# A one-hot comparison whose constant row is read from PSUM instead of SBUF, in a graph network kernel

## The chip, the cores and the metric

The kernel runs on one core of a Trainium2 chip. The core has five engines that run side by side and wait for each other through semaphores: PE (TensorE, matrix products), DVE (VectorE), ACT (ScalarE), POOL (GpSimd) and SP (SyncE, which here only issues transfers). SBUF is the large on-chip memory that all of them use, PSUM the small one of eight banks into which TensorE writes. The metric is the device time of one execution in microseconds (us), lower is better; the kernel's time is the median of several executions.

## The reference

Two graph network layers over 12,500 nodes with 128 features and 400,000 edges, sorted by destination node:

```
h = relu(layernorm(x));  feats = h @ W
alp[e] = table[type[e]] + table[type[swapped e]]
x = x + segment_sum(feats[src] * alp, dst) + bias
h = relu(layernorm(x))
agg = segment_sum(edge_attr, src) / max(count(src), 1)       # 96 features an edge
h' = relu([h, agg] @ W1 + b1) @ W2 + b2;  h' = h' * sigmoid(h' @ Wa + ba)
x = x + relu([h, h'] @ W3 + b3) @ W4 + b4
```

The two segment sums are the work: one by `dst` over rows of `feats`, one by `src` over rows of `edge_attr`.

## The kernel before

Edges come in 125 superblocks of 3200 edges, that is 25 tiles of 128 edges; five tiles make a group (`q`), five groups a superblock (`s`). A segment sum is made on TensorE: for a tile of 128 edges DVE builds a one-hot matrix that has a 1 where an edge's node number, taken relative to the start of a window of 128 nodes, equals the column's number; a product of the edges' rows with this matrix adds each row to its node's column.

The program first sorts the edges by source node (up to about 543 us), and then goes through two phases.

**Phase one** sums `edge_attr` by source. For each tile POOL issues one indirect gather of 128 rows of 96 numbers into `ring` (L458), with row numbers that it takes from `idx_b` in SBUF. For each group:

- ACT copies five columns of ids into `idx_b` (`indices_b`, L676) as soon as TensorE has finished the same group of the superblock before, so POOL may run up to 25 gathers ahead.
- DVE builds the group's five one-hots in one instruction (`onehots_b`, L916): it compares `iota_f`, the row 0 to 127 repeated five times, with `rel_all`, the edges' relative node numbers, each repeated 128 times. Both are in SBUF. 640 columns come out.
- DVE runs five lookups of the edge type in the table (`lookups`, L890; they serve the other layer), and a small part of the layer norm of 100 nodes (`norm`).
- TensorE adds the five tiles' products in a bank of PSUM, 2, 3 or 4 (`windows_b`, L509), waiting for the landing of each tile.
- DVE adds that bank to `accb` in SBUF (`flush_b`, L923), and goes on to the next group's one-hot.

In the same phase TensorE makes `feats` through banks 5 and 6, and SP writes them out.

**Phase two** gathers rows of `feats` (L470) and sums them by destination, with one-hots scaled by `alp` (L935), and runs the dense layers of the second network for superblocks that are complete (L953 and L966 read sums out of bank 0, L976 multiplies `z2` and `att`, both in SBUF). It uses bank 1 for `z1`.

The order on each engine is the program's order; nothing is planned. Before phase one ACT copies 25 transposed blocks out of banks 0 to 3 (L670). Bank 1 is not used from then until phase two on the path that these inputs take (the branch for other inputs, with `general` set, doesn't run).

Of the kernel before, what the change touches and what calls it, by code (L numbers as in the profile page):

```python
# [58 lines left out]
def gnn_program(nc, x, src, dst, edge_attr_96, edge_type_201, L0_gnn_weight, L0_gnn_alpha, L0_gnn_bias,  # L59
# [3 lines left out]
    ALU, ACT, AX = mybir.AluOpType, mybir.ActivationFunctionType, mybir.AxisListType  # L63
# [7 lines left out]
    P = 128  # L71
    J = 25
# [6 lines left out]
    W = 128  # L79
# [10 lines left out]
    G = Q  # L90
# [13 lines left out]
    with ctx:  # L104
        def sb(name, shape, dt=fp32):
            return ctx.enter_context(nc.sbuf_tensor(name, shape, dt))

        def sem(name):
            return ctx.enter_context(nc.semaphore(name))
# [8 lines left out]
        iota_f = sb("iota_f", [P, WG])  # L118
# [57 lines left out]
        onehot_b = [onehot[:, c * Q * P:(c + 1) * Q * P].rearrange("p (g n) -> p g n", n=P) for c in range(3)]  # L176
        onehot_a = onehot[:, 0:Q * WG].rearrange("p (k n) -> p k n", n=WG)
        OB = [0, 1, 0, 1, 2]
# [36 lines left out]
        bank = [ctx.enter_context(nc.psum_tensor(f"bank{k}", [P, 512], fp32)) for k in range(8)]  # L215
# [8 lines left out]
        s_const = sem("s_const")  # L224
# [13 lines left out]
        s_ktc = sem("s_ktc")  # L238
# [7 lines left out]
        s_general = sem("s_general")  # L246
        s_idxb = sem("s_idxb")
        s_ohb = sem("s_ohb")
        s_bmm = sem("s_bmm")
        s_bflush = sem("s_bflush")  # L250
        s_type = sem("s_type")
# [64 lines left out]
        for steps, lo, length, at, b in SORTS:  # L316
            for p, k in steps:
                STAGES.append((k, *merge_stage(p, k, lo, lo + length), at - lo, b))
                b = 1 - b
            SORT_END.append((len(STAGES), b))  # L320
        assert [b for _, b in SORT_END] == [0, 0, 1, 0]
        ALONE = [0]
        for k, lower, alone, at, b in STAGES:
# [297 lines left out]
        def _(act):  # L621
# [78 lines left out]
            def net(t, between=lambda q: None):  # L700
# [28 lines left out]
                nc.scalar.activation(yT[:, :], bank[6][:, 0:TN], ACT.Identity, bias=b4[:, :]).then_inc(s_yT, 1)  # L729
                between(4)  # L730

            act.wait_ge(s_ids, 1)
            for q in range(NQ):
                indices_b(0, q, first=True)
# [41 lines left out]
        def _(dve):  # L776
# [102 lines left out]
            dve.wait_ge(s_over, 9)  # L879
            nc.vector.tensor_scalar(general[:, :], worst1[:, :], 0.0, None, ALU.is_gt).then_inc(s_general, 1)  # L880
            dve.wait_ge(s_types, 16)

            def lookups(s, q):
                if q == 0:
                    nc.vector.tensor_copy(type_f[:, :], type_all[:, ds(s * J, J)]).then_inc(s_type, 1)
                    dve.wait_ge(s_type, s + 1)
                dve.wait_ge(s_look, NQ * s + q + 1)
                for k in range(Q):
                    j = q * Q + k
                    last = nc.vector.scalar_tensor_tensor(junk[:, k, :], iota_f[:, 0:R1], type_f[:, j:j + 1],  # L890
                                                          alpha_row[:, :], ALU.is_equal, ALU.mult,
                                                          accum_out=v_t[:, j:j + 1])
                last.then_inc(s_look, 1)
# [19 lines left out]

            def onehots_b(s, q):
                dve.wait_ge(s_bmm, NQ * s + FREE[q])
                nc.vector.tensor_tensor(onehot_b[OB[q]], iota_f[:, 0:W].unsqueeze(1).to_broadcast([P, G, W]),  # L916
                                        rel_all[:, ds(s * J + q * Q, Q)].unsqueeze(2).to_broadcast([P, G, W]),
                                        ALU.is_equal).then_inc(s_ohb, 1)

# [146 lines left out]
            with dve.Else():  # L1066
                with dve.Fori(0, NS) as s:
                    for q in range(NQ):
                        onehots_b(s, q)
                        lookups(s, q)  # L1070
                        norm(s, q)
                        flush_b(s, q)
                zero_acc()
                with dve.Fori(0, LAG) as s:
                    superblock(s, False)
                with dve.Fori(LAG, NS) as s:
                    superblock(s, True)
                with dve.Fori(NS - LAG, NS) as t:
                    for part in range(5):
                        net(t, part, s_flush, NS)  # L1080
# [22 lines left out]
```

## Time and profile before

| what | us |
|---|---|
| median of 3 executions | 8716.52 (8708.72 to 8743.65) |
| the profiled execution | 8719.62 |
| its span, first to last instruction | 8717.8 |

The profile is one execution recorded by the hardware profiler. A row of the timeline gives the start in us from the start of the span, the duration, the engine, the line of the kernel, the operation, and what it writes and reads; in square brackets stand the engine's idle time just before it and what ended that. "Issue" is idle time in which the engine waited for nothing that the profile shows. Busy times of POOL are less exact than those of other engines. TensorE's granted clock was 0.588 of full speed over the span.

### The profile page before, as it was taken

The numbers are of one execution on the slowest core, as the hardware profiler recorded it, in microseconds if no ns is written. First come the engines' busy times: TensorE is split into PE (matmuls) and PEld (weight loads), VectorE is DVE, ScalarE is ACT, GpSimd is POOL, SyncE is SP. The second block draws the span as 40 slices with busy tenths as digits, with TensorE's granted clock in tenths as the row PEclk, the third lists the DMA queues.
The fourth block names the chain that finished last, engine by engine and source line by source line (L and its number), as shares of the span: only waits on it lengthen the run. The fifth ranks groups of instructions, "written<-read, shape, count | busy, mean of one in ns | idle before, by whom it ended". The sixth has DMA issues, their size and how long they took to land.

```text
span 8717.8 us, 86261 instructions
## 1 busy us (share of the span) xinstructions
PE 4926.4 (57%) x18027; PEld 3460.9 (40%) x18027; DVE 3796.3 (44%) x13962; ACT 1700.2 (20%) x4220; POOL 6220.8 (71%) x6264
## 2 busy tenths in 40 slices
PE   0025555555555555555555666666666666666666
PEld 0013333333333333333333555555555555555555
DVE  9874444444444444444444333333333333333332
ACT  2111111111111111111110222222222222222222
POOL 0037777777777777777777777777777777777776
PEclk9975555555555555555555666666666666666666
DMA  3012221122222212221122222222222222222221
GB/s 35 15 26 40 40 40 40 40 40 40 40 40 40 40 40 40 40 40 40 40 40 49 55 56 56 56 56 56 56 56 56 56 56 56 56 56 56 56 56 46
DMA packets 311909, 400.39 MB, mean 46 GB/s; under 512 B 156882, under 2 KB 211383, under 8 KB 311638
## 3 DMA queue, kind: packets, MB, share of 16 engines
q0 software_dynamic: 200000, 358.80, 18.2%
q1 hardware_dynamic: 108880, 40.19, 2.4%
q10 hardware_dynamic: 3008, 1.19, 0.1%
q14 instruction: 17, 0.14, 0.0%
q8 instruction: 4, 0.07, 0.0%
HBM read 382.05 MB, written 16.00 MB: 46 GB/s over the span
## 4 chain that ended last, share of the span: by engine, by line
POOL 64%; issue 25%; DVE 5%; DMA 3%; PE 2%; POOLq 1%; ACT 1%; DVEq 0%; SPq 0%; ACTq 0%
POOL ring L458 35%; POOL ring L470 29%; DVE acc L821 3%; DMA ring<-feats_d,idx_a 1%; DVE acc L820 1%; PE bank L520 1%; DMA ring<-in_edge_attr,idx_b 1%; DVE onehot L935 0%; DMA acc<-in_src 0%; PE bank L557 0%; POOLq L454 0%; POOLq L452 0%; POOLq L466 0%; DMA keys_d<-acc 0%; PE bank L509 0%
## 5 line engine op out<-in xcount | busy, mean ns | idle before, releaser
L458 POOL DMA_INDIRECT ring<-in_edge_attr,idx_b x3125 | 3253.6, 1041 | 1497.1 <-issue 947.1
L470 POOL DMA_INDIRECT ring<-feats_d,idx_a x3125 | 2959.3, 947 | 955.4 <-issue 936.5
L509 PE MATMUL bank<-onehot,ring 128*97 128x128 f32 x6250 | 2135.3, 465 | 1900.3 <-DMA ring<-in_edge_attr,idx_b 1182.3
L509 PEld LDWEIGHTS bank<-onehot,ring 128*97 128x97 f32 x6250 | 1259.3, 263 | 2776.1 <-DMA ring<-in_edge_attr,idx_b 1839.6
L520 PE MATMUL bank<-onehot,ring 128*128 128x128 f32 x6250 | 1757.2, 418 | 891.5 <-DMA ring<-feats_d,idx_a 451.5
L520 PEld LDWEIGHTS bank<-onehot,ring 128*128 128x128 f32 x6250 | 1314.2, 285 | 1304.4 <-DVE onehot L935 897.9
L935 DVE TENSOR_SCALAR onehot<-iota_f,rel_t,alp_t 128x128 f32<-128x128 f32 x3125 | 1000.8, 360 | 1273.2 <-PE bank L520 1220.1
L890 DVE SCALAR_TENSOR_TENSOR junk<-iota_f,type_f,alpha_row 128x201 bf16<-128x201 f32 x3125 | 1140.3, 425 | 15.4
L923 DVE TENSOR_TENSOR accb<-accb,bank 97x128 f32 x625 | 179.8, 288 | 2138.4 <-PE bank L509 2138.3
L916 DVE TENSOR_TENSOR onehot<-iota_f,acc 128x640 f32<-128x640 f32 x625 | 518.6, 830 | 46.7 <-issue 46.7
L676 ACT ACTIVATE idx_b<-acc 128x5 int32 (+1 forms) x625 | 129.2, 207 | 1998.2 <-PE bank L509 1994.5
L941 DVE TENSOR_TENSOR acc<-acc,bank 128x128 f32 x125 | 36.1, 289 | 862.1 <-PE bank L520 862.1
L488 PE MATMUL bank<-ident,acc 125*128 125x125 f32 x25 | 6.1, 399 | 543.7 <-DVE acc L821 543.7
L676 ACT ACT_TABLE_LOAD x124 | 159.1, 1283 | 775.1 <-PE bank L509 775.1
L697 ACT ACTIVATE idx_a<-src_all 128x5 int32 (+1 forms) x625 | 128.6, 206 | 920.7 <-PE bank L520 913.8
L697 ACT ACT_TABLE_LOAD x122 | 156.5, 1283 | 737.6 <-PE bank L520 737.6
L820 DVE TENSOR_TENSOR acc<-acc 125x1152 f32<-125x1152 f32 (+37 forms) x215 | 242.9, 1130 | 34.5 <-DMA acc<-keys_d 20.3
L890 DVE DVE_READ_ACCUMULATOR junk<-iota_f,type_f,alpha_row 128x1 f32 x3125 | 253.5, 81 | 0.0
L821 DVE TENSOR_TENSOR acc<-acc 125x1152 f32<-125x1152 f32 (+37 forms) x215 | 241.9, 1125 | 0.0
L976 DVE TENSOR_TENSOR h<-z,att 128x200 f32<-128x200 f32 x125 | 46.2, 369 | 415.1 <-ACT att L722 415.1
L488 PEld LDWEIGHTS bank<-ident,acc 125*128 125x128 f32 x25 | 4.1, 172 | 545.4 <-issue 543.7
L537 PE MATMUL bank<-hT,w1x 128*128 128x100 f32 x500 | 173.1, 449 | 60.1 <-ACT aT L710 60.1
(114 smaller groups left out, 4137.2 us busy)
## 6 DMA issues: line engine op xcount, KB each, us to landing
ring<-in_edge_attr,idx_b POOLq DMA_INDIRECT x3125, 2.6
ring<-feats_d,idx_a POOLq DMA_INDIRECT x3125, 2.5
x_t<-in_x SPq DMA_DIRECT2D x250, 50.0 KB
feats_d<-f_t SPq DMA_DIRECT2D x125, 50.0 KB
out<-y_t SPq DMA_DIRECT2D x125, 50.0 KB
vswap_d<-v_all SPq DMA_DIRECT2D x123, 12.5 KB
acc<-in_src SPq DMA_DIRECT2D x1, 1562.5 KB
keys_d<-acc SPq DMA_DIRECT2D x1, 1562.5 KB
```

Of the source, the lines that this page charges most:

```text
L458: gp.indirect_dma_start(ring[:, j, 0:FE], None, edge_attr_96[:, :], bass.IndirectOffsetOnAxis(ap=idx_b[:, j:j + 1], axis=0)).then_inc(s_ga ...
L470: gp.indirect_dma_start(ring[:, j, :], None, feats_d[:, :], bass.IndirectOffsetOnAxis(ap=idx_a[:, j:j + 1], axis=0)).then_inc(s_gath[j], 16)
L509: last = nc.tensor.matmul(bank[2 + OB[q]][0:FC, 0:W], ring[:, j, 0:FC], onehot_b[OB[q]][:, k, :], start=k == 0, stop=k == Q - 1)
L520: nc.tensor.matmul(bank[4][:, 0:W], ring[:, j, :], onehot_a[:, k, 0:W], start=j == 0, stop=j == J - 1).then_inc(s_mm, 1)
L676: nc.scalar.activation(idx_b[:, q * Q:(q + 1) * Q], id_all[:, ds(s * J + q * Q, Q)], ACT.Copy).then_inc(s_idxb, 1)
L697: nc.scalar.activation(idx_a[:, q * Q:(q + 1) * Q], src_all[:, ds(s * J + q * Q, Q)], ACT.Copy).then_inc(s_idxa, 1)
L820: nc.vector.tensor_tensor(places(1 - b, at + start, dims), below, above, ALU.min)
L821: last = nc.vector.tensor_tensor(places(1 - b, at + start + k, dims), below, above, ALU.max)
L890: last = nc.vector.scalar_tensor_tensor(junk[:, k, :], iota_f[:, 0:R1], type_f[:, j:j + 1], alpha_row[:, :], ALU.is_equal, ALU.mult, accum ...
L916: nc.vector.tensor_tensor(onehot_b[OB[q]], iota_f[:, 0:W].unsqueeze(1).to_broadcast([P, G, W]), rel_all[:, ds(s * J + q * Q, Q)].unsqueeze ...
L923: nc.vector.tensor_tensor(accb[0:FC, at], accb[0:FC, at], bank[2 + OB[q]][0:FC, 0:W], ALU.add).then_inc(s_bflush, 1)
L935: nc.vector.tensor_scalar(onehot_a[:, k, 0:W], iota_f[:, 0:W], rel_t[:, j:j + 1], alp_t[:, j:j + 1], ALU.is_equal, ALU.mult).then_inc(s_oh, 1)
```

## The change

ACT writes the row 0 to 127 once into bank 1 of PSUM, behind the copies of the transposed blocks, and DVE's one-hot of phase one reads that row from there instead of from `iota_f` in SBUF. The other input, `rel_all`, and the output stay in SBUF. DVE waits once for the new copy, before the first group.

```diff
+        s_iota = sem("s_iota")
...
+            act.wait_ge(s_const, 5)
+            act.wait_ge(s_ktc, J)
+            nc.scalar.activation(bank[1][:, 0:W], iota_f[:, 0:W], ACT.Copy).then_inc(s_iota, 1)
             act.wait_ge(s_ids, 1)
             for q in range(NQ):
                 indices_b(0, q, first=True)
...
             dve.wait_ge(s_types, 16)
+            dve.wait_ge(s_iota, 1)
...
             def onehots_b(s, q):
                 dve.wait_ge(s_bmm, NQ * s + FREE[q])
-                nc.vector.tensor_tensor(onehot_b[OB[q]], iota_f[:, 0:W].unsqueeze(1).to_broadcast([P, G, W]),
+                nc.vector.tensor_tensor(onehot_b[OB[q]], bank[1][:, 0:W].unsqueeze(1).to_broadcast([P, G, W]),
                                         rel_all[:, ds(s * J + q * Q, Q)].unsqueeze(2).to_broadcast([P, G, W]),
                                         ALU.is_equal).then_inc(s_ohb, 1)
```

## Rows read from the trace of the kernel before

**Rows 1.** The page's chain that ended last: shares of the span by engine.
```profile
POOL 64%; issue 25%; DVE 5%; DMA 3%; PE 2%; POOLq 1%; ACT 1%; DVEq 0%; SPq 0%; ACTq 0%
```

**Rows 2.** The page's costliest groups: busy us, mean ns, idle before and its releaser.
```profile
L458 POOL DMA_INDIRECT ring<-in_edge_attr,idx_b x3125 | 3253.6, 1041 | 1497.1 <-issue 947.1
L470 POOL DMA_INDIRECT ring<-feats_d,idx_a x3125 | 2959.3, 947 | 955.4 <-issue 936.5
```

**Rows 3.** Line L458: ns min/median/max; idle before it until (us, times).
```profile
L458 POOL DMA_INDIRECT ring<-in_edge_attr,idx_b x3125: 940/944/3018, 553.7 to 4758.4; - x196
...
  ACT idx_b L676: 549.9, 17
```

**Rows 4.** Line L509 (PE and its loads): what it waited for (us, times).
```profile
  DMA ring<-in_edge_attr,idx_b: 3021.9, 3673
```

**Rows 5.** Stretches: busy us (count) of PE, PEld, DVE, ACT, POOL; clock, DMA.
```profile
577.00:4760.00 4183.00, 2246.16 (x6613) 1327.18 (x6613) 1922.84 (x8358) 560.09 (x1366) 3234.82 (x3110) 0.50 0.20 40
4762.00:8674.00 3912.00, 2646.49 (x11288) 2108.60 (x11288) 1350.67 (x5099) 1019.55 (x2470) 2959.20 (x3125) 0.63 0.22 56
```

**Rows 6.** Timeline of one group in phase one, DVE and POOL.
```profile
2499.73 0.82 DVE L916 TENSOR_TENSOR onehot<-iota_f,acc 128x640 f32<-128x640 f32 x1
2499.83 1.54 POOL L458 DMA_INDIRECT ring<-in_edge_attr,idx_b  x1 [0.30 <-issue]
...
2500.47 0.43 DVE L890 SCALAR_TENSOR_TENSOR junk<-iota_f,type_f,alpha_row 128x201 bf16<-128x201 f32 x1
...
2501.51 0.42 DVE L890 SCALAR_TENSOR_TENSOR junk<-iota_f,type_f,alpha_row 128x201 bf16<-128x201 f32 x1
2501.67 1.08 POOL L458 DMA_INDIRECT ring<-in_edge_attr,idx_b  x1 [0.30 <-issue]
```

**Rows 7.** Timeline: first and last gathers that lie behind a L890, and a L916.
```profile
574.59 0.97 POOL L458 DMA_INDIRECT ring<-in_edge_attr,idx_b  x1 [0.30 <-issue]
...
577.11 1.30 POOL L458 DMA_INDIRECT ring<-in_edge_attr,idx_b  x1 [0.30 <-issue]
...
4755.24 1.49 POOL L458 DMA_INDIRECT ring<-in_edge_attr,idx_b  x1 [0.30 <-issue]
...
4757.04 1.08 POOL L458 DMA_INDIRECT ring<-in_edge_attr,idx_b  x1 [0.30 <-issue]
```

**Rows 8.** Timeline of phase two: L976 and a gather.
```profile
5820.52 0.37 DVE L976 TENSOR_TENSOR h<-z,att 128x200 f32<-128x200 f32 x1 [3.27 <-ACT att L722]
5820.66 1.04 POOL L470 DMA_INDIRECT ring<-feats_d,idx_a  x1 [0.30 <-issue]
```

**Rows 9.** Timeline: first and last gathers that start inside L923.
```profile
599.82 0.29 DVE L923 TENSOR_TENSOR accb<-accb,bank 97x128 f32 x1 [2.17 <-PE bank L509]
599.97 0.94 POOL L458 DMA_INDIRECT ring<-in_edge_attr,idx_b  x1 [0.31 <-issue]
...
4735.43 0.29 DVE L923 TENSOR_TENSOR accb<-accb,bank 97x128 f32 x1 [2.17 <-PE bank L509]
4735.58 0.94 POOL L458 DMA_INDIRECT ring<-in_edge_attr,idx_b  x1 [0.30 <-issue]
```

**Rows 10.** DVE's groups by shape: busy us, mean ns, idle before.
```profile
L923 DVE TENSOR_TENSOR accb<-accb,bank 97x128 f32 x625 | 179.8, 288 | 2138.4 <-PE bank L509 2138.3
...
L953 DVE TENSOR_TENSOR x_t<-bank,x_t 100x128 f32<-100x128 f32 x125 | 36.5, 292 | 13.3 <-PE bank L527 1.6
...
L820 DVE TENSOR_TENSOR acc<-acc 125x128 f32<-125x128 f32 x11 | 3.1, 283 | 0.0
```

**Rows 11.** Timeline at the start of phase one: two one-hots in a row.
```profile
580.47 0.83 DVE L916 TENSOR_TENSOR onehot<-iota_f,acc 128x640 f32<-128x640 f32 x1
...
584.18 0.82 DVE L916 TENSOR_TENSOR onehot<-iota_f,acc 128x640 f32<-128x640 f32 x1
```

**Rows 12.** Line L670: ns min/median/max, first and last start.
```profile
L670 ACT ACTIVATE acc<-bank x25: 404/436/468, 544.2 to 549.9; 128x125 f32<-128x125 f32 x25
```

**Rows 13.** Timeline of ACT ahead of the first gather.
```profile
552.60 0.59 ACT L676 ACTIVATE idx_b<-acc 128x5 int32<-128x5 int32 x5 [2.29 <-DVE acc L864]
```

## The prediction

> **What bounds the kernel now.** I read the chain that ended last first [rows 1]. POOL makes up 64% of it, and the "issue" time between POOL's instructions most of the other 25%; the next engine, DVE, has 5%. So the kernel is two long rows of indirect gathers, 3125 in each phase, one after another on POOL, and other work hides behind them.
>
> The costliest groups [rows 2] then show that the two phases are not equal. A gather of phase one has a mean of 1041 ns, one of phase two 947 ns, though it fetches fewer bytes. The view of line L458 [rows 3] tells why the mean misleads: its median is 944 ns and its maximum 3018, so most gathers are as fast as in phase two and some are held. Nothing else paces this stretch. POOL's idle time before a gather is "issue" (947.1 us [rows 2], 0.30 each), while only 17 gathers follow a wait for an index [rows 3]. TensorE in turn waits for landed rows (3021.9 us over 3673 waits [rows 4]).
>
> By stretches [rows 5], POOL is busy 3234.82 us with 3110 gathers between 577 and 4760 us. At the median of 0.944 us they would need 2935.8. So 299 us of phase one are gathers held by something. Phase two, 3125 gathers in 2959.20 us, shows that POOL can go through a whole phase with almost none of that.
>
> The timeline of one group of five gathers [rows 6] shows what holds them. The one-hot L916 starts at 2499.73 and ends at 2500.55. The gather that started 0.10 us behind it takes 1.54 us: it ends 0.82 us after the one-hot does. Normally it takes 0.94. So, by these rows, a gather needs something 0.12 us after its start that L916 occupies until its end. (A gather that starts before the one-hot goes through in its 0.94.) In the whole phase 376 gathers are held by L916 like this (the first at 577.11, the last at 4755.24 [rows 7]), mean 1.526 us; of the 374 that start at least 0.045 us behind a one-hot and would need that something before its end, 373 are held. Another 577 are held by the lookups L890 that follow it, mean 1.085 and never above 1.15 (first at 574.59, last at 4757.04 [rows 7]; one at 2501.67 [rows 6]).
>
> 376 x (1.526 - 0.944) = 219 us, 577 x (1.085 - 0.944) = 81 us: together 300, which accounts for the 299.
>
> The hold repeats because the phase is locked. The last gather of a group lands, TensorE finishes, L923 and L916 run, and L916 starts some 2.7 us after that gather's end. The third gather behind it starts 2.80 us after that end (two gathers of 0.94 and three gaps of 0.306). Four of the five groups of a superblock fall into that trap; the fifth (q = 0, which waits for longer) starts its one-hot about 3.1 us after, too late to catch that gather.
>
> **The change, part by part.**
>
> *Removed: one of L916's two SBUF inputs.* Which DVE operations hold a gather? L976, with two SBUF inputs, holds all 8 gathers of phase two that fall into it; one of these takes 1.04 us [rows 8]. L923, with one input in SBUF and one in PSUM, is of the same kind and length as a short one-hot, and 26 gathers start 0.06 to 0.15 us behind it and would need the contested thing before its end: all 26 take 0.94 or 0.95 (first and last [rows 9]). So I take the whole 219 us as removed. The bounds are 0 (the hold does not go) and 219. The other end is not excluded by L923, since its SBUF input is the first operand; in the changed L916 it is the second. L953 has that order, but no gather of this trace falls into its window. The Trainium skill says, page SBUF — State Buffer, section Who interferes with whom, that VectorE contends with a GpSimd instruction that reads SBUF only where it has two SBUF inputs or runs in a two-port mode, whatever the order. By that rule the 219 us go entirely.
>
> *What is late next.* The gather that today is held 0.58 us is followed by one that meets the lookups, today always at the same place: 0.10 + 1.54 + 0.30 = 1.94 us behind the one-hot's start, which is 0.16 us into the fourth lookup, L890 at 2501.51 [rows 6]. It then takes 1.08. Freed, it starts at 0.10 + 0.94 + 0.30 = 1.34 us, between 1.28 and 1.46 for offsets of 0.04 to 0.22. Lookups start 0.74, 1.09, 1.44, 1.78 and 2.13 us behind the one-hot (the first and the fourth [rows 6]). Those that hold a gather do it when it starts 0.09 to 0.25 us after them, until they end (0.42 us). Of the new starts, only 1.28 to 1.34 fall into such a slot, and then for under 0.1 us. The gather after it starts past 2.59 and finds the lookups over. I replayed this arithmetic on the offsets of the trace's one-hots: with the one-hot holding it gives 298 us of hold (299 measured), without it 42, all from lookups. So the lookups' 81 us become 42, another 39 saved. Bounds of what they cost afterwards: 0, and 131 when one gather in each of 625 groups is held by the longest seen, 1.15 - 0.94 = 0.21.
>
> *The one-hot's own length.* L916 takes 0.82 us for 640 columns [rows 6]. With an input in PSUM, 128 columns take 288 (L923) and 292 (L953, same operand order), two SBUF inputs 283 [rows 10]; so 5 to 9 ns more, which I take as nothing. The upper bound is all of L953's time taken as rate: 640 x 292 / 128 = 1.46 us. It is hidden either way: when gathers were ahead, at the start, one-hots followed each other at 3.71 us [rows 11], while five gathers now take 6.24 at best (5 x 1.247). The cover is 2.5 us a group; without it, each 0.1 us would cost 62 us. What it does change is where the lookups fall. The Trainium skill, page VectorE: DVE Perf Modes, section on the TRN2 errata, gives an operation out of PSUM 120 cycles of fixed cost against 58 out of SBUF: 65 ns more at its 0.96 GHz, which the 5 to 9 ns here don't bear out. With that shift my replay gives 60 instead of 42, so 18 us less gain.
>
> *Added: one ScalarE copy of 128 columns into bank 1.* L670 takes 404 to 468 ns for 125 columns [rows 12]; this is one more of its kind. It stands behind the last of these, where ScalarE waits 2.29 us for the ids before L676 [rows 13]. Queued behind it are the first indices, for which POOL waits; 0.47 fits into 2.29. If it did not, it would cost under half a microsecond. Its wait for the transposes is on ScalarE's own count. DVE's one wait for it stands before the first one-hot, after all the unpacking that these same ids come out of, and finds it done. Cost 0. No DMA is added or moved, and nothing on SP's or POOL's queue.
>
> *Does POOL stay the bound?* The gather needs an index freed 20 gathers earlier, and the 17 waits of today don't grow by a pace 6% higher. Phase two runs 3125 wider gathers at this pace. What ends the phase follows the last gather and moves along whole.
>
> Sum: 219 + 39 = 258 us off phase one, 0 elsewhere. The profiled execution took 8719.6 (span 8717.8 and 1.8 around it), 3 us over the median of 8716.5. From the median: 8716.5 - 258 = 8458.5, say 8459 us, 3.0% less.
>
> **Rivals.**
>
> *The hold stays* (chance 0.06): the second operand alone, from SBUF, is enough to occupy what a gather needs. For it: no row shows that order. Against it: L923's 26 [rows 9]. Time 8716 us, within a microsecond.
>
> *The hold moves to the lookups in full* (0.08): freed gathers meet a lookup in every group at the worst place. For it: 577 gathers are already held there, and a one-hot longer by some hundredths would move the new starts into a slot. Against it: the hold ends at 0.21 us, and the freed offsets mostly fall between slots. Then 131 us stay: 8716.5 - (300 - 131) = 8548.
>
> *Slower: the one-hot out of PSUM becomes the pace* (0.02). Reading a broadcast row 5 times from one bank could run at a fraction of the rate. A group takes 4183 / 625 = 6.7 us now against a loop of 3.71, so L916 must grow by 3.0 us, to 3.8, before the kernel is slower than before; at 4.0 it would be 8716 + 625 x 0.2, or 8840. The rows' worst is 1.46.
>
> **Numbers.** Forecast 0.84, the three rivals 0.06, 0.08, 0.02. The forecast's own range is 300 us saved (no hold left: 8417) to 219 less a lookup share risen by 20 (8518). The range that holds 8 in 10 reaches to the moved hold: 8417 to 8548. A measurement tells 0.5% (44 us) from no change. Faster: 0.92; within: 0.06; slower: 0.02.
>
> **What would show it.** Right: L458's mean at 0.95 to 0.96 us and its maximum after the first three gathers near 1.15; no gather of 1.5 us behind L916; L916 at 0.83; the start of phase two 258 us earlier, and phase two unchanged. Wrong: gathers still at 1.5 behind L916 (the second operand counts); L916 well above 1.4; waits of TensorE for L916 grown at the cost of those for landed rows; or two held gathers per group in the lookups.

## The result and the profile after

The changed kernel takes 8457.63 us (median of 4 runs, 8457.38 to 8459.4) against 8713.19 for the kernel before (4 runs): ratio 0.970, 95% interval 0.9678 to 0.9722. The forecast was 8459. The profiled execution took 8459.4 us with a span of 8457.6, 260.2 less than the span before.

The page of the changed kernel, its costliest groups (busy us, mean ns, idle before). The one-hot is now L921, the gather of phase one L459, of phase two L471:

```profile
L459 POOL DMA_INDIRECT ring<-in_edge_attr,idx_b x3125 | 2991.7, 957 | 1496.9 <-issue 938.3
L471 POOL DMA_INDIRECT ring<-feats_d,idx_a x3125 | 2960.1, 947 | 956.4 <-issue 938.3
...
L921 DVE TENSOR_TENSOR onehot<-bank,acc 128x640 f32<-128x640 f32 x625 | 515.3, 824 | 46.7 <-issue 46.7
```

Set against [rows 2], the gathers of phase one are busy 261.9 us less (3253.6 to 2991.7), the idle time in front of them is the same to 0.2 us, and phase two is the same to 1 us. So the gain lies in the length of these gathers alone. By stretches (busy us of PE, PEld, DVE, ACT, POOL), beside [rows 5]:

```profile
577.00:4500.00 3923.00, 2247.38 (x6614) 1326.94 (x6614) 1898.96 (x8358) 559.92 (x1366) 2972.78 (x3110) 0.50 0.21 43
```

The same 3110 gathers took 3234.82. At 0.944 each they need 2935.8, so 37 us of hold are left of 299. PE's and DVE's busy times hardly moved: the same work fits into 260 us less. What lines L459 and L510 waited for (us, times), beside [rows 3, 4]:

```profile
  issue: 938.3, 3079
  ACT idx_b L677: 558.6, 46
```

```profile
  DMA ring<-in_edge_attr,idx_b: 2504.7, 3673
  DVE onehot L921: 901.4, 623
```

POOL still waits for nothing that matters: 544.87 of the 558.6 us are the wait before the first gather, and the other 45 gaps in which an index came last are as short as all others, 0.30 us. TensorE's wait for landed rows shrank from 3021.9 to 2504.7 and is still its largest: the gathers are still the pace. The timeline of one group, beside [rows 6]:

```profile
2570.88 0.82 DVE L921 TENSOR_TENSOR onehot<-bank,acc 128x640 f32<-128x640 f32 x1
2571.05 0.94 POOL L459 DMA_INDIRECT ring<-in_edge_attr,idx_b  x1 [0.30 <-issue]
2572.30 0.94 POOL L459 DMA_INDIRECT ring<-in_edge_attr,idx_b  x1 [0.30 <-issue]
```

The gather starts 0.17 us behind the one-hot, where one of before took 1.5, and takes 0.94. In all of phase one 369 gathers start so (before: 374). One is longer than 0.95 us, at 0.96; before, 373 were held. Behind the lookups 436 are held, mean 1.031, max 1.15: 436 x (1.031 - 0.944) = 38 us.

The added copy, ahead of the first indices, beside [rows 13]:

```profile
550.21 0.28 ACT L735 ACTIVATE bank<-iota_f 128x128 f32<-128x128 f32 x1
...
552.41 0.59 ACT L677 ACTIVATE idx_b<-acc 128x5 int32<-128x5 int32 x5 [1.92 <-DVE acc L868]
```

It took 0.28 us, ScalarE's wait shrank from 2.29 to 1.92, and it cost nothing.

### The profile page after: what moved, and what is told of

Read it like the earlier page. It is cut to its first block, busy times and chain, and to the rows that moved or that the text cites. A ratio compares the mean times of both kernels' runs of the same rounds, so it can differ in the third digit from the quotient of the medians.

```text
span 8457.6 us, 86263 instructions
## 1 busy us (share of the span) xinstructions
PE 4946.4 (58%) x18027; PEld 3479.2 (41%) x18027; DVE 3770.2 (45%) x13962; ACT 1700.1 (20%) x4221; POOL 5959.7 (70%) x6264
## 4 chain that ended last, share of the span: by engine, by line
POOL 62%; issue 26%; DVE 5%; DMA 3%; PE 2%; POOLq 1%; ACT 1%; SPq 0%; DVEq 0%; ACTq 0%
POOL ring L459 32%; POOL ring L471 30%; DVE acc L825 3%; DMA ring<-in_edge_attr,idx_b 1%; DMA ring<-feats_d,idx_a 1%; DVE acc L824 1%; PE bank L521 1%; PE bank L510 0%; DVE onehot L940 0%; DMA acc<-in_src 0%; PE bank L558 0%; POOLq L453 0%; POOLq L455 0%; POOLq L467 0%; DMA keys_d<-acc 0%
## 5 line engine op out<-in xcount | busy, mean ns | idle before, releaser
L459 POOL DMA_INDIRECT ring<-in_edge_attr,idx_b x3125 | 2991.7, 957 | 1496.9 <-issue 938.3
L471 POOL DMA_INDIRECT ring<-feats_d,idx_a x3125 | 2960.1, 947 | 956.4 <-issue 938.3
L510 PE MATMUL bank<-onehot,ring 128*97 128x128 f32 x6250 | 2136.0, 465 | 1638.5 <-DMA ring<-in_edge_attr,idx_b 922.9
L510 PEld LDWEIGHTS bank<-onehot,ring 128*97 128x97 f32 x6250 | 1258.9, 263 | 2515.5 <-DMA ring<-in_edge_attr,idx_b 1581.8
L921 DVE TENSOR_TENSOR onehot<-bank,acc 128x640 f32<-128x640 f32 x625 | 515.3, 824 | 46.7 <-issue 46.7
```

The costliest lines, as they stand in the source:

```text
L459: gp.indirect_dma_start(ring[:, j, 0:FE], None, edge_attr_96[:, :], bass.IndirectOffsetOnAxis(ap=idx_b[:, j:j + 1], axis=0)).then_inc(s_ga ...
L471: gp.indirect_dma_start(ring[:, j, :], None, feats_d[:, :], bass.IndirectOffsetOnAxis(ap=idx_a[:, j:j + 1], axis=0)).then_inc(s_gath[j], 16)
L510: last = nc.tensor.matmul(bank[2 + OB[q]][0:FC, 0:W], ring[:, j, 0:FC], onehot_b[OB[q]][:, k, :], start=k == 0, stop=k == Q - 1)
L921: nc.vector.tensor_tensor(onehot_b[OB[q]], bank[1][:, 0:W].unsqueeze(1).to_broadcast([P, G, W]), rel_all[:, ds(s * J + q * Q, Q)].unsqueez ...
```

## The experiments

The theory: a gather that starts behind a DVE operation with two SBUF inputs, and needs what that occupies before it ends, is held until the end; with one SBUF input and one in PSUM it is not. The rivals: the gain comes from the shift that the added copy and wait make, or from keeping one-hot and lookups off the same tile; only one certain operand matters; the hold belongs to the run of operations and moves within it; freed gathers would soon find VectorE or TensorE as the pace. The runs were made on several chips, on which the kernel before had medians of 8727 to 8750 us, so the ratio against the kernel before on the same chip is what is compared; an expectation in us was made for 8716. On the chip of the repeated one-hots and of the exchange, the kernel before took 8726.68 to 8755.67, so differences of a few tenths of a per cent are read there from the gathers and the spans of the traces.

**The row in another SBUF tile.** Changed kernel; a second SBUF tile is added, and its name replaces `bank[1]` in two places:

```diff
-nc.scalar.activation(bank[1][:, 0:W], iota_f[:, 0:W], ACT.Copy).then_inc(s_iota, 1)
+nc.scalar.activation(iota_2[:, 0:W], iota_f[:, 0:W], ACT.Copy).then_inc(s_iota, 1)
...
-nc.vector.tensor_tensor(onehot_b[OB[q]], bank[1][:, 0:W].unsqueeze(1).to_broadcast([P, G, W]),
+nc.vector.tensor_tensor(onehot_b[OB[q]], iota_2[:, 0:W].unsqueeze(1).to_broadcast([P, G, W]),
```

> As the changed kernel, with the same ScalarE copy and the same wait, but the copy of the row goes to a second SBUF tile and the one-hot reads it there. Theory (an operation with two SBUF inputs holds gathers that start behind it): the hold comes back whole, some 376 gathers of 1.5 us, 8700 to 8720 us. Rival A (the one-hot and the lookups got into each other's way at the one tile that both read) and rival B (the added copy and wait shift the phase, and that is the gain): 8458 us, as with PSUM.

Measured 8725.14 against 8726.75, ratio 0.9998 (0.9988 to 1.0007). From its page:

```profile
L460 POOL DMA_INDIRECT ring<-in_edge_attr,idx_b x3125 | 3261.1, 1044 | 1496.8 <-issue 945.7
...
L922 DVE TENSOR_TENSOR onehot<-iota,acc 128x640 f32<-128x640 f32 x625 | 518.0, 829 | 46.7 <-issue 46.7
```

The whole hold is back: 394 gathers behind the one-hot lose 225 us, and those behind lookups 81. Neither the copy, nor the wait, nor a tile of its own gives anything; PSUM does.

**The lookups from PSUM as well.** Changed kernel, with

```diff
-nc.vector.scalar_tensor_tensor(junk[:, k, :], iota_f[:, 0:R1], type_f[:, j:j + 1],
+nc.vector.scalar_tensor_tensor(junk[:, k, :], bank[1][:, 0:R1], type_f[:, j:j + 1],
```

and the ScalarE copy 201 columns wide.

> The changed kernel, and the lookups read the row from the same bank (201 columns of it). Theory: the 37 us that gathers behind lookups still lose go too; 8458 - 37 = 8421 us, no gather of phase one over 0.96 us after the first three. Rival (what holds a gather behind a lookup is the lookup's accumulator or its bf16 output, not its second SBUF input): 8458 us, 400 or more gathers still at up to 1.15 us.

Measured 8418.53, ratio 0.9649 (0.9636 to 0.9662), against 0.970 for the change. From its page:

```profile
L459 POOL DMA_INDIRECT ring<-in_edge_attr,idx_b x3125 | 2955.0, 946 | 1496.8 <-issue 941.0
...
L895 DVE SCALAR_TENSOR_TENSOR junk<-bank,type_f,alpha_row 128x201 bf16<-128x201 f32 x3125 | 1132.0, 423 | 15.4
```

2955.0 is 3125 x 0.944 plus 5, and these 5 are the first three gathers (below). After them no gather is above 0.96. This is faster than both kernels, and it is the end of this road: phase one now has the gather length of phase two.

**Only the lookups from PSUM.** As the last, with the one-hot's row from `iota_f` again.

> The kernel before, with only the lookups reading the row from PSUM; the one-hot reads SBUF as before. Theory: the 81 us of lookups go and the 219 us of the one-hot stay, 8716 - 81 = 8635 us; gathers are either at 0.94 or near 1.5 us. Rival (the gather is held by the back-to-back run of the six operations, and freeing it at one moves the hold to the other): near 8716 us, with more or longer holds behind the one-hot.

Measured 8628.75, ratio 0.9892 (0.9877 to 0.9908), 94 us of 8716. The page's gathers of phase one, and two pieces of its timeline:

```profile
L459 POOL DMA_INDIRECT ring<-in_edge_attr,idx_b x3125 | 3161.6, 1012 | 1496.9 <-issue 944.1
```

```profile
604.22 0.82 DVE L921 TENSOR_TENSOR onehot<-iota_f,acc 128x640 f32<-128x640 f32 x1
604.34 1.52 POOL L459 DMA_INDIRECT ring<-in_edge_attr,idx_b  x1 [0.30 <-issue]
606.17 0.94 POOL L459 DMA_INDIRECT ring<-in_edge_attr,idx_b  x1 [0.30 <-issue]
```

363 gathers are held behind the one-hot, 208 us, and none behind lookups: the next one, at 606.17, takes 0.94 where before it took 1.08. The two holds come off one by one: 94 us here and 8716 x 0.030 = 261 for the one-hot, 355 if each is taken alone, against 8716 x 0.0351 = 306 for both at once. The sum counts 49 us twice. About as much, 54 us, is what the holds do to each other: the lookups' hold fell by 43 with the change of the one-hot alone (81 to 38), and the one-hot's by 11 here (219 to 208).

**The numbers in PSUM, the row in SBUF.** Kernel before, with

```diff
+nc.vector.tensor_copy(bank[1][:, 0:Q], rel_all[:, ds(s * J + q * Q, Q)]).then_inc(s_relp, 1)
+dve.wait_ge(s_relp, NQ * s + q + 1)
 nc.vector.tensor_tensor(onehot_b[OB[q]], iota_f[:, 0:W].unsqueeze(1).to_broadcast([P, G, W]),
-                        rel_all[:, ds(s * J + q * Q, Q)].unsqueeze(2).to_broadcast([P, G, W]),
+                        bank[1][:, 0:Q].unsqueeze(2).to_broadcast([P, G, W]),
```

> The kernel before, where VectorE first copies the group's five columns of relative numbers into a bank of PSUM, waits for that, and the one-hot reads the row from SBUF as its first input and the numbers from PSUM as its second. Theory: one SBUF input is enough, whichever it is; no gather is held behind the one-hot. The copy and its wait put one-hot and lookups about 0.25 us later behind the landed gather, by which the arithmetic of the prediction leaves 71 us behind lookups in place of 42: 8455 to 8500 us. Rival (the row read five times over is what holds gathers, and the numbers don't matter): 8716 us or more.

Measured 8482.88, ratio 0.9723 (0.9708 to 0.9738). Its page has

```profile
L459 POOL DMA_INDIRECT ring<-in_edge_attr,idx_b x3125 | 3018.7, 966 | 1496.7 <-issue 939.6
...
L919 DVE TENSOR_TENSOR onehot<-iota_f,bank 128x640 f32<-128x640 f32 x625 | 512.7, 820 | 24.9 <-issue 2.4
```

69 us of hold are left, of which the first three gathers have 5 and those behind lookups 65 (575 gathers), where the arithmetic had 71 behind lookups. No gather is held behind the one-hot, so it does not matter which input is in PSUM; but the one-hot now starts 0.2 us later and only 32 gathers fall into it, so this says less on the operand than the change itself does, where the SBUF input is the second and 369 fall into it. That the lookups hold 65 us and not 38 is the price of the shift.

**The one-hot twice, and four times.** Changed kernel, with one (or three) of these ahead of the real one-hot, each waited for:

```diff
+nc.vector.tensor_tensor(spare[:, :, :], bank[1][:, 0:W].unsqueeze(1).to_broadcast([P, G, W]),
+                        rel_all[:, ds(s * J + q * Q, Q)].unsqueeze(2).to_broadcast([P, G, W]),
+                        ALU.is_equal).then_inc(s_dup, 1)
```

> The changed kernel with the one-hot built twice out of PSUM, the first time into a spare tile that nothing reads; some 0.88 us more on VectorE ahead of TensorE in each group. Theory (a cover of 2.5 us a group): no cost; the lookups fall later behind the landed gather, for which the arithmetic of the prediction leaves 26 us of hold in place of 42: 8435 to 8465 us, one-hot to one-hot still at 6.2 to 6.3 us. Rival (VectorE and TensorE are the pace once gathers run freely): 0.88 x 625 = 550 us more, 9000 us.

> The same with three spare one-hots, some 2.65 us more in each group. Theory: the loop without gathers, 3.71 us at the start of the phase, becomes 6.36 and is now longer than the 6.24 us of five gathers, so the cover is just used up: 8458 + 625 x (6.36 - 6.27) = 8515 us, at most 8650 where the groups with the layer norm and the feats run longer, and POOL begins to wait for indices. Rival (cover much larger, TensorE and VectorE overlap more than that loop says): 8440 to 8460 us.

Twice: 8465.75 (8450.13 to 8467.27), ratio 0.9675 (0.9659 to 0.9691), and a span of 8448.3 against the change's 8457.6: no cost. Its gathers have 36 us of hold (2985.7 of 3125 x 0.944), 31 without the first three, where the arithmetic had 26. Four times: 8523.78, ratio 0.9741 (0.9724 to 0.9757). The timeline of the second, its real one-hots alone; its first gather of phase two; what its gathers of phase one waited for; and what TensorE's products of that phase waited for, apart from idle time without a releaser:

```profile
2499.93 0.82 DVE L935 TENSOR_TENSOR onehot<-bank,acc 128x640 f32<-128x640 f32 x1
...
2506.20 0.82 DVE L935 TENSOR_TENSOR onehot<-bank,acc 128x640 f32<-128x640 f32 x1
...
2512.49 0.82 DVE L935 TENSOR_TENSOR onehot<-bank,acc 128x640 f32<-128x640 f32 x1
...
4567.22 0.94 POOL L473 DMA_INDIRECT ring<-feats_d,idx_a  x1 [23.46 <-ACT idx_a L700]
```

```profile
  ACT idx_b L679: 622.1, 189
```

```profile
  DVE onehot L935: 1569.5, 375
```

One-hots follow each other at 6.27 and 6.29 us there, five gathers need 6.24, and POOL begins to wait for indices (189 waits against 46). TensorE's line shows no wait for a landing any more. The span is 65.9 us longer than the change's (8523.5 against 8457.6), where 57 were expected. POOL's trace has it in three parts: some 13 us in longer gathers of phase one, 34 in idle time before them (1530.7 us against 1496.9), and 19 before phase two, as TensorE now finishes that much behind the last gather. So the cover of the one-hot is some 2.5 us a group, as the first groups of the phase had shown [rows 11].

**The lookups ahead of the one-hot.** Kernel before, two lines exchanged:

```diff
-                        onehots_b(s, q)
                         lookups(s, q)
+                        onehots_b(s, q)
```

> The kernel before, both inputs of the one-hot in SBUF, with the five lookups of a group ahead of its one-hot in place of behind it. Theory (a gather is held when it starts behind such an operation and reads before its end, so the place in time decides): the one-hot starts 1.74 us later, behind the start of the fourth gather, and holds fewer; the arithmetic of the prediction on the new places leaves 176 of 300 us, 8716 - 124 = 8592 us, within 8560 to 8640. Rival (each one-hot costs POOL its length, wherever it stands): 8716 us.

Measured 8646.27, ratio 0.988 (0.9863 to 0.9896): 105 us of 8716 gained, where 124 were expected. In us it is 6 outside the stated bounds; by the ratio, on 8716, it would be 8611 and inside. The ratio is kind here: by the traces the gathers of phase one are 83 us shorter than before (3253.6 to 3170.3), and the span 73 (8717.8 to 8644.9). Two places of its timeline:

```profile
2500.61 1.09 POOL L458 DMA_INDIRECT ring<-in_edge_attr,idx_b  x1 [0.30 <-issue]
2500.80 0.82 DVE L916 TENSOR_TENSOR onehot<-iota_f,acc 128x640 f32<-128x640 f32 x1
2502.00 0.94 POOL L458 DMA_INDIRECT ring<-in_edge_attr,idx_b  x1 [0.30 <-issue]
...
2508.03 0.81 DVE L916 TENSOR_TENSOR onehot<-iota_f,acc 128x640 f32<-128x640 f32 x1
2508.25 1.42 POOL L458 DMA_INDIRECT ring<-in_edge_attr,idx_b  x1 [0.30 <-issue]
```

With both inputs in SBUF, 137 gathers are held behind the one-hot in place of 376: where a gather starts ahead of it and the next behind its end, it costs nothing. The lookups now hold 993 in place of 577, 153 us in place of 81. So the place in time decides, as the theory has it, and the gain is given back to the lookups in good part. With 3170.3 us of gathers (3125 x 0.944 = 2950) 220 us are left. The first three gathers have 5 of them, and 9 come from a median of 947 ns in place of 944, which phase two of this run has as well, so that it does not belong to the exchange. That leaves 206, where the arithmetic had 176.

**One tensor input, in SBUF or in PSUM.** Changed kernel, the one-hot as five operations, each with the row as its only tensor and a column of numbers as a scalar per partition; the second kernel reads `bank[1]` in place of `iota_f`:

```diff
+for k in range(Q):
+    last = nc.vector.tensor_scalar(onehot_b[OB[q]][:, k, :], iota_f[:, 0:W],
+                                   rel_all[:, ds(s * J + q * Q + k, 1)], None, ALU.is_equal)
+last.then_inc(s_ohb, 1)
```

> The one-hot of a group as five tensor_scalar operations of 128 columns, each with one SBUF tensor as input (the row) and its column of numbers as a scalar per partition; row in SBUF. The rule as tested so far (two SBUF tensor inputs hold, one does not): no gather held behind a one-hot, 8440 to 8475 us. Rival (an operation with one SBUF input that runs at two columns a cycle holds too, as at the start of the phase, where a tensor_scalar of 3100 columns took 1.77 us and the gather inside it 1.48): each gather that starts in the five one-hots is held by up to 0.2 us, as behind lookups, 500 or more gathers of 1.0 to 1.15 us, 8480 to 8560 us.

> The same five tensor_scalar operations with the row in PSUM: no SBUF tensor input at all, and one column a cycle at most. Both theories: no gather held behind a one-hot, only by lookups, which lie some 0.6 us later; 8440 to 8475 us. If gathers are held here as well, the scalar per partition, which is read from SBUF, is what holds them.

Measured 8504.17, ratio 0.9738 (0.9721 to 0.9754), from SBUF and 8528.75, ratio 0.9768 (0.9752 to 0.9784), from PSUM. The first lies in the rival's range, the second outside what either theory said. The DVE groups of the two kernels, SBUF first:

```profile
L922 DVE TENSOR_SCALAR onehot<-iota_f,acc 128x128 f32<-128x128 f32 x3125 | 710.3, 310 | 49.3 <-issue 49.3
```

```profile
L922 DVE TENSOR_SCALAR onehot<-bank,acc 128x128 f32<-128x128 f32 x3125 | 865.0, 343 | 49.8 <-issue 49.8
```

Busy time by operation (they overlap) is 710.3 / 3125 = 0.227 us from SBUF and 0.277 from PSUM. Between 2000 and 2600 us, 74 gathers start inside the five operations from SBUF, and 33 take over 0.95, nearly all of these 1.02 or less; from PSUM it is none of 87. So one SBUF tensor is not always harmless: in this faster operation it holds too, though only for the rest of an operation of 0.3 us. That is little (1.6 us of these 600), and the rival had expected 500 or more gathers of 1.0 to 1.15 us. The kernel before shows the same in its phase two, where L935 is such an operation and reads the row from SBUF:

```profile
5807.97 0.35 DVE L935 TENSOR_SCALAR onehot<-iota_f,rel_t,alp_t 128x128 f32<-128x128 f32 x1 [0.97 <-PE bank L520]
5808.14 0.99 POOL L470 DMA_INDIRECT ring<-feats_d,idx_a  x1 [0.30 <-issue]
```

The gather ends 0.81 us after L935. Of the 1242 gathers that start inside an L935, 226 take over 0.95 us, at most 1.07, which costs phase two some 10 us. Most of them, 164, start 0.15 to 0.21 us behind it, where only 24 others go through. What it is in such an operation that holds, its speed or its scalars from SBUF beside the row, these runs do not separate; scalars alone do not (none of 87). The times of the two kernels are set by something else: the lookups, moved later by five longer operations, hold more gathers again (10 and 16 us of the 600). All of phase one has 87 us of hold in the first kernel (3036.7 busy - 2950) and 111 in the second (3060.9 busy), where the change has 42.

## Why the prediction was right

*The sum.* Predicted were 258 us off phase one. The gathers of phase one are 261.9 us shorter in the profile, and the median fell by 255.6. Of the 262, 219 are the one-hot's and 43 the lookups'. Phase two and the idle times moved by a microsecond or less each.

*The hold of the one-hot, 219 us.* Gone whole. That the second input comes from SBUF, which no row of before could rule on, does not bring it back (1 of 369 gathers above 0.95). The rival in which the hold stays is out by that and by the SBUF copy of the row (ratio 0.9998), which has the change's copy and wait without its PSUM. Of the operations that hold a gather the prediction named those with two SBUF inputs; it passed over L935 in the same trace, which holds with one, though as a tensor_scalar, a kind that the change does not use. By the Trainium skill, page SBUF — State Buffer, section Who interferes with whom, VectorE contends with GpSimd's reads of SBUF with two SBUF inputs, and with GpSimd in a mode that uses two ports. The runs agree on the inputs: 373 of 374 held with two SBUF inputs, 1 of 369 over 0.95 us with one. The 33 of 74 with one SBUF tensor in the faster operation would fit the mode, which no run here shows as such. Which port or wire it is, the traces don't show; they show the gather ending 0.82 us after the operation does.

*The lookups, 81 us to 42.* 38 measured. This was the term that hung on the exact place of each gather, and it came out because the one-hot kept its length and its place. The experiments show how easily it would have gone otherwise: 65 us with a shift of 0.2 us, 153 with the two exchanged. The arithmetic was 4 us off here, and 6 and 5 where the one-hot or the lookups shifted by a known time (71 against 65, 26 against 31). The rival of the moved hold was right in kind, then, and wrong for this change. For the exchange, the arithmetic, which took only the offsets of before, was some 30 us short. What it lacked is not settled; TensorE's start in each group moved there, which the arithmetic left out.

*The one-hot's length, nothing.* 824 ns out of PSUM against 830 out of SBUF: no cost. The Trainium skill's page VectorE: DVE Perf Modes, section The TRN2 errata, gives 120 cycles of fixed cost out of PSUM against 58 out of SBUF; this one-hot does not show the difference, and the measurement decides. The slower rival would have needed one of 3.8 us; four one-hots in a row, some 3.4 us, made the span 66 us longer than the change's, as the loop of the first groups said.

*The added copy and the pace.* 0.28 us in a wait of 2.29, as argued. TensorE still waits for landings, so POOL is still the pace. One small point was wrong: the waits for an index did grow, from 17 to 46, but the 29 new ones are no longer than the usual gap, so nothing was lost.

## What to carry to other kernels

Where POOL issues indirect gathers back to back, look at the longest of them, not at their mean, and at what VectorE ran when they started: an operation with two SBUF inputs holds a gather for its rest. Moving one input into PSUM frees it. Here that cost no length for the one-hot (824 ns against 830) and the lookups (423 against 425), but a tensor_scalar grew from 310 to 343. It pays for every such operation that runs beside gathers (here the lookups were worth another 0.5%), and only where POOL is the pace. Where such an operation can't be moved, its place relative to the gathers is worth a look, but a new place must be worked through for all operations that follow it.

## What the runs showed of the hardware that was not expected

The first three gathers of phase one, the same in all kernels, are the longest. In the timeline of the changed kernel:

```profile
552.29 1.77 DVE L864 TENSOR_SCALAR acc<-acc 128x3100 int32<-128x3100 int32 x1
...
553.55 1.48 POOL L459 DMA_INDIRECT ring<-in_edge_attr,idx_b  x1 [544.87 <-ACT idx_b L677]
554.10 3.39 DVE L868 TENSOR_TENSOR acc<-acc,group_f 128x3100 int32<-128x3100 int32 x1
555.33 2.97 POOL L459 DMA_INDIRECT ring<-in_edge_attr,idx_b  x1 [0.30 <-issue]
557.40 3.41 DVE L871 SCALAR_TENSOR_TENSOR acc<-acc,rank_col 128x3125 f32<-128x3125 int32 x1
558.61 3.02 POOL L459 DMA_INDIRECT ring<-in_edge_attr,idx_b  x1 [0.30 <-issue]
560.84 3.41 DVE L875 TENSOR_REDUCE over<-acc 128x1 f32<-128x3125 f32 x1
561.93 0.94 POOL L459 DMA_INDIRECT ring<-in_edge_attr,idx_b  x1 [0.31 <-issue]
```

The second and the third start inside L868 and L871, which have two SBUF inputs, and end 0.81 and 0.82 us after them: a hold of 2 us, as long as the rest of the operation. A reduction of 3.41 us, as long and with as many columns but with one SBUF input, holds none. The first starts inside a tensor_scalar with one SBUF input and a constant, which takes 1.77 us for 3100 columns, about half of L868's time. It ends 0.97 us after it, 0.15 later than the others, so that all of its 1.48 us is not shown to be this hold.

And in the kernel before the hold behind lookups never exceeds 0.21 us, although a lookup lasts 0.42: a gather that starts less than 0.09 us behind a lookup's start (0.045 for the one-hot) goes through.
